# An adaLN RWKV attention stage with r in split products, k and v read from PSUM, and additions done by accumulating transfers

## The chip, the cores and the metric

The kernel runs on one core of a Trainium2 chip. The metric is device time in microseconds for one execution. Engines: TensorE (PE in the rows, its weight loads PEld), VectorE (DVE), ScalarE (ACT), GpSimd (POOL) and SyncE (SP), which issues the DMAs of the kernel before.

## The reference

A transformer block on x of shape (8, 1024, 512). First the attention, an RWKV time mix:

```python
h = layernorm(x) * (1 + ca) + sa                 # modulation by a conditioning vector, per batch
xx = h shifted by one token
k = (h*mk + xx*(1-mk)) @ Wk.T ; v = (h*mv + xx*(1-mv)) @ Wv.T ; sr = sigmoid((h*mr + xx*(1-mr)) @ Wr.T)
# scan over time t, per channel, with the state (aa, bb, pp), pp a running maximum
q  = max(pp, u + k_t);  y_t = (exp(pp-q)*aa + exp(u+k_t-q)*v_t) / (exp(pp-q)*bb + exp(u+k_t-q))
q2 = max(pp + w, k_t);  aa = exp(pp+w-q2)*aa + exp(k_t-q2)*v_t ;  bb = the same with 1 for v_t ;  pp = q2
x = x + ga * ((sr * y) @ Wo.T)
```

Then a feed-forward stage on the first 2048 tokens (gelu(h @ w1) @ w2, weighted, gated, added to x). The change does not touch that stage.

## The kernel before

The attention runs in 16 steps s of 512 tokens, two to a batch (h = 0, 1). Channels lie on partitions, time along the free dimension. Each step has two halves u of 256 channels (tiles of 128 x 2 x 512). A program written out by hand gives each engine its order; semaphores alone tie the engines together, and `over_batches` runs batch 0, a loop, and the last batch.

In a step, VectorE takes statistics of the x tile two steps ahead (`stats`, `aggregate`, `neg_mean_rstd`); ScalarE normalises it (`rstd_of`, `normalise`); TensorE transposes it into `misc` (two PSUM banks, shared with the out projection); ScalarE applies the modulation (`modulate`) into `hT`. For k, v and r (m = 0, 1, 2) ScalarE multiplies `hT` by the mix vector (`mixprods`) and VectorE adds the shifted part (`add_shifted`) into `mix[m]`. For k and v the mix is cut into a leading part in fp32r (`mix_leading` on ScalarE) and the rest (`mix_rest` on VectorE), and the product is made of three fp32r matmuls: hi by hi, hi by lo, lo by hi. r is one fp32 matmul for each tile of weights; such a matmul stands in the trace as two records.

`project` writes into `proj[m]`, one pair of PSUM banks each for k, v and r. ScalarE copies k and v into SBUF (`evacuate_kv`) and takes r (`evacuate_r`). VectorE scans the running maximum over k and subtracts it (`running_max`, into `kp`); ScalarE makes the weights by exponentials (`state_weights`: e1, ha; `output_weight`: gw); VectorE scans the denominator states, multiplies v (`weighted_values`), scans the numerator states, forms gw*v (`weighted_output`), adds states (`denominator`, `numerator`), multiplies 1 + exp(-r) into the denominator (`full_denominator`). ScalarE inverts that by a logarithm and an exponential (`log_den`, `inverse`), and VectorE multiplies (`output`) into `yT`.

TensorE multiplies yT of the step before by `wo_ga`, the out weights scaled by the batch's gate; VectorE makes `wo_ga` once a batch (`gate_projection`) and adds the product to x in `xres` (`residual`). SyncE loads x for that and stores the sum.

## Time and profile before

| what | value |
|---|---|
| time, median of 3 runs | 1645.86 us (1644.88 to 1646.19) |
| the profiled execution: its time and its span | 1645.78 us, 1644.0 us |
| TensorE busy over the span | 1580.9 us, 96% |
| VectorE busy | 1076.0 us, 65% |
| ScalarE busy | 917.8 us, 56% |
| GpSimd busy | 8.3 us, 1% |

The attention takes the first 900 us or so, the feed-forward stage the rest. Shares of the whole span mix the two, so stretches of the attention have to be read by themselves. Matmul records overlap: what a matmul costs is the distance from one start to the next, not its duration. The same holds, by some 0.1 us, for VectorE and ScalarE.

### The profile page before, as it was taken

What the parts mean: (1) busy time and instruction counts of PE and PEld (TensorE: products, weight loads), DVE (VectorE), ACT (ScalarE), POOL (GpSimd) and SP (SyncE); (2) the same over time, 40 slices, a digit from 0 to 9 for tenths busy, and PEclk for the clock granted to TensorE, in tenths of its full rate; (3) what the DMA queues carried; (4) which work ended last, traced back from release to release, by engine and by line L of the source; (5) the groups of instructions that cost most, each with busy time, mean ns of one, the idle gap of its engine ahead of it and who ended that gap; (6) DMA issues with size and microseconds to landing.
All of it is one profiled execution on the core that took longest, in us unless ns stands there. A gap on an engine that the chain in (4) does not pass through costs nothing. (4 is left out here: it accounts for less than half of the span.)

```text
span 1644.0 us, 17248 instructions
## 1 busy us (share of the span) xinstructions
PE 1580.9 (96%) x6085; PEld 1113.7 (68%) x6085; DVE 1076.0 (65%) x1409; ACT 917.8 (56%) x1251; POOL 8.3 (1%) x14
## 2 busy tenths in 40 slices
PE   5989999999999999999999599999999999999997
PEld 3655666566665666565663488888888888888886
DVE  4899999999999999999894643232323332333336
ACT  4787887878878888888862562232323232222221
POOL 0000000000000000000000000000000000000000
PEclk9999999999999999999999799999999999999999
DMA  7001221112211122111311401010000000000212
GB/s 282 26 8 52 84 77 56 53 51 83 77 33 58 69 83 77 32 51 51 109 52 71 159 26 52 1 50 2 26 26 26 27 26 26 26 26 3 87 51 102
DMA packets 48277, 93.62 MB, mean 57 GB/s; under 512 B 3892, under 2 KB 3912, under 8 KB 48224
## 3 DMA queue, kind: packets, MB, share of 16 engines
q1 hardware_dynamic: 48224, 92.88, 16.3%
q8 instruction: 37, 0.61, 0.2%
q14 instruction: 16, 0.13, 0.0%
HBM read 71.87 MB, written 21.00 MB: 56 GB/s over the span
## 5 line engine op out<-in xcount | busy, mean ns | idle before, releaser
L1083 ACT ACTIVATE h_raw<-up 128x512 f32<-128x512 f32 x128 | 76.5, 597 | 470.0 <-PE up L1175 469.3
L1244 DVE TENSOR_TENSOR h_lo<-h_raw,h_hi 128x512 fp32r<-128x512 f32 x128 | 88.4, 692 | 242.3 <-ACT h_hi L1088 242.3
L528 PE MATMUL proj<-whole,wT 128*128 128x512 f32 x512 | 225.0, 593 | 2.0 <-DVE whole L707 2.0
L1254 DVE TENSOR_TENSOR y<-down,y 128x512 f32<-128x512 f32 x128 | 88.3, 691 | 211.7 <-PE down L1193 211.7
L546 PE MATMUL misc<-wo_ga,yT 128*128 128x512 f32 x512 | 225.1, 593 | 1.4 <-DVE wo_ga L794 1.4
L523 PE MATMUL proj<-mix_hi,wT_hi 128*128 128x512 f32 x512 | 215.5, 421 | 6.8 <-DVE mix_lo L714 6.8
L1173 PE MATMUL up<-xT_hi,w_hi 128*128 128x512 f32 x512 | 201.0, 393 | 5.1 <-issue 3.8
L524 PE MATMUL proj<-mix_lo,wT_hi 128*128 128x512 f32 x512 | 203.1, 397 | 0.0
L525 PE MATMUL proj<-mix_hi,wT_lo 128*128 128x512 f32 x512 | 203.1, 397 | 0.0
L1191 PE MATMUL down<-w_hi,h_hi 128*128 128x512 f32 x512 | 199.5, 390 | 0.9 <-ACT h_raw L1115 0.9
L1175 PE MATMUL up<-xT_hi,w_lo 128*128 128x512 f32 x512 | 200.1, 391 | 0.0
L1174 PE MATMUL up<-xT_lo,w_hi 128*128 128x512 f32 x512 | 199.9, 391 | 0.0
L1193 PE MATMUL down<-w_hi,h_lo 128*128 128x512 f32 x512 | 199.4, 389 | 0.0
L1192 PE MATMUL down<-w_lo,h_hi 128*128 128x512 f32 x512 | 199.4, 389 | 0.0
L546 PEld LDWEIGHTS misc<-wo_ga,yT 128*128 128x128 f32 x512 | 96.6, 190 | 119.0 <-issue 115.1
L528 PEld LDWEIGHTS proj<-whole,wT 128*128 128x128 f32 x512 | 97.2, 190 | 112.3 <-issue 107.0
L707 DVE SCALAR_TENSOR_TENSOR whole<-hT,one_less_mix,whole 128x512 f32<-128x512 f32 x192 | 134.9, 746 | 11.9 <-ACT whole L346 11.8
L346 ACT ACTIVATE whole<-hT,chan 128x512 f32<-128x512 f32 x192 | 123.9, 711 | 2.5 <-DVE mix_lo L714 2.5
L523 PEld LDWEIGHTS proj<-mix_hi,wT_hi 128*128 128x128 f32 x512 | 96.8, 189 | 39.9 <-DVE mix_lo L714 12.9
L1173 PEld LDWEIGHTS up<-xT_hi,w_hi 128*128 128x128 f32 x512 | 96.5, 189 | 27.3 <-issue 4.4
L524 PEld LDWEIGHTS proj<-mix_lo,wT_hi 128*128 128x128 f32 x512 | 96.9, 189 | 25.6 <-issue 4.8
L525 PEld LDWEIGHTS proj<-mix_hi,wT_lo 128*128 128x128 f32 x512 | 96.5, 189 | 23.5
(123 smaller groups left out, 2207.9 us busy)
## 6 DMA issues: line engine op xcount, KB each, us to landing
xin<-in_x SPq DMA_DIRECT2D x16, 1024.0 KB, 5.4
xres<-in_x SPq DMA_DIRECT2D x16, 1024.0 KB, 7.4
ffn_wraw<-in_w SPq DMA_DIRECT2D x16, 1024.0 KB, 5.4
out<-xres SPq DMA_DIRECT2D x15, 1024.0 KB, 4.7
x<-out SPq DMA_DIRECT2D x4, 1024.0 KB, 7.3
out<-y SPq DMA_DIRECT2D x16, 256.0 KB, 2.0
y<-out SPq DMA_DIRECT2D x3, 1024.0 KB, 12.0
whole<-in_wmod SPq DMA_DIRECT2D x1, 2048.0 KB, 14.5
```

The lines of the kernel that those rows point to most:

```text
L523: nc.tensor.matmul(proj[m][:, i], hi, mix_hi[:, m, c], start=(c == 0), stop=False)
L524: nc.tensor.matmul(proj[m][:, i], hi, mix_lo[:, m, c], start=False, stop=False)
L525: last = nc.tensor.matmul(proj[m][:, i], lo, mix_hi[:, m, c], start=False, stop=(c == CT - 1))
L528: last = nc.tensor.matmul(proj[m][:, i], per["wT"][:, m - SPLIT, c, d * P:(d + 1) * P], mix[m][:, c], start=(c == 0), stop=(c == CT - 1))
L546: last = nc.tensor.matmul(misc[:, t % 2], yT[:, h, c, t * P:(t + 1) * P], wo_ga[:, c], start=(c == 0), stop=(c == CT - 1))
L707: nc.vector.scalar_tensor_tensor(out=mix[m][:, c], in0=hT[:, c, 0:ST], scalar=per["one_less_mix"][:, m, c:c + 1], in1=mix[m][:, c], op0=AL ...
L1173: nc.tensor.matmul(up[:, f], hi, xT_hi[:, c, ts], start=(c == 0), stop=False)
L1174: nc.tensor.matmul(up[:, f], hi, xT_lo[:, c, ts], start=False, stop=False)
L1175: last = nc.tensor.matmul(up[:, f], lo, xT_hi[:, c, ts], start=False, stop=(c == CT - 1))
L1191: nc.tensor.matmul(down[:, t], hi, w2_hi[:, q, f], start=(f == 0), stop=False)
L1192: nc.tensor.matmul(down[:, t], hi, w2_lo[:, q, f], start=False, stop=False)
L1193: last = nc.tensor.matmul(down[:, t], lo, w2_hi[:, q, f], start=False, stop=(f == FT - 1))
```

## The change

- r is made of split products like k and v (SPLIT = 3); `mix_lo` takes the place of `mix` in memory, so `mixprods` waits until the step before has made that product.
- VectorE reads k and v from PSUM; `evacuate_kv` is gone, and TensorE may write k again when `kp` is made, v again when both products with v are.
- The numerator add becomes a DMA that GpSimd issues, adding the numerator states into `num`; `output` waits for it.
- SyncE copies x to the output in DRAM, VectorE multiplies the out projection by the gate, and GpSimd issues DMAs that add the product into the output. `wo_ga` and `gate_projection` are gone.
- The order changes: TensorE transposes the step after next, and makes the second half's k, ahead of the first half's r. VectorE's and ScalarE's orders are written anew, with a gw for each half; the low part of v (`mix_rest(s + 1, 1)`) stands ahead of the running max.
- The denominator is still multiplied on VectorE and inverted on ScalarE, with `inverse` right behind `log_den`.

```diff
-SPLIT = 2
+SPLIT = 3
...
-        mix_lo = sb("mix_lo", [P, SPLIT, CT, ST], F32R)
-        whole = sb("whole", [P, 2, CT, ST])
-        mix = [whole[:, 0], whole[:, 1], whole[:, 1]]
+        whole_at = nc.sbuf_base
+        whole = sb("whole", [P, SPLIT, CT, ST])
+        mix_lo = nc.alloc_sbuf_tensor_at("mix_lo", [P, SPLIT, CT, ST], F32R, offset=whole_at)
+        mix = [whole[:, 0], whole[:, 1], whole[:, 2]]
...
-            def residual(step, wait_stored):
-
-                if wait_stored:
-                    sp.wait_ge(out_stored, step * 16)
-                sp.dma_start(xres[:], x_rows[bass.ds(step, 1)].rearrange("o p t c -> (o p) t c")
-                             ).then_inc(xres_loaded, 16)
-                sp.wait_ge(res_ready, step * 4 + 4)
-                sp.dma_start(out_rows[bass.ds(step, 1)].rearrange("o p t c -> (o p) t c"), xres[:]
-                             ).then_inc(out_stored, 16)
+            def residual(step, half, second):
+
+                if second:
+                    sp.wait_ge(out_stored[1], step * 16)
+                sp.dma_start(out_tokens[bass.ds(step, 1)], x_tokens[bass.ds(step, 1)]).then_inc(x_copied[half], 16)
...
-                    if not first and h == 0:
-
-                        sp.wait_ge(wo_ready, b * 4)
+                    if not first and h == 1:
+
+                        sp.wait_ge(res_ready, b * 8)
                         load_gate(b)
...
+            def add_states(u, p, q, old):
+                st = state[:, p]
+
+                if old:
+                    pool.wait_ge(num_added, u * 16)
+                pool.wait_ge(n2_ready, u + 1)
+                pool.wait_ge(num_state, u * 2 + 2)
+                pool.dma_start(num[:, q], st[:, 1, :, 0:ST], accum_op=ALU.add).then_inc(num_added, 16)
+
+            def add_to_out(step):
+                pool.wait_ge(x_copied[step % 2], step // 2 * 16 + 16)
+                for t in range(0, TT_, 2):
+                    pool.wait_ge(res_ready, step * 4 + t + 2)
+                    pool.dma_start(out_rows[step, :, t:t + 2], xres[:, t:t + 2], accum_op=ALU.add
+                                   ).then_inc(out_stored[t // 2], 16)
+
+            for s in range(STEPS):
+                for p in range(2):
+                    add_states(s * 2 + p, p, p, s * 2 + p > 0)
+                if s > 0:
+                    add_to_out(s - 1)
+            step = STEPS - 1
+            pool.wait_ge(x_copied[1], B * 16)
+            for t in range(TT_):
+                pool.wait_ge(res_ready, step * 4 + t + 1)
+                pool.dma_start(out_rows[step, :, t], xres[:, t], accum_op=ALU.add).then_inc(out_stored[t // 2], 16)
+            for half in range(2):
+                pool.wait_ge(out_stored[half], (step + 2) * 16)
...
-                if m == 0 and old:
-
-                    act.wait_ge(mixlo_ready, s * 2 * SPLIT - 2)
-                if m == 1 and old:
-
-                    act.wait_ge(in_psum[2], s * 2)
-                if m == 2:
-
-                    act.wait_ge(mixlo_ready, s * 2 * SPLIT + 4)
+                if old:
+
+                    act.wait_ge(in_psum[m], s * 2)
...
                     if ahead:
-                        modulate(s + 1, nb, range(0, 2), False)
+                        modulate(s + 1, nb, range(CT), False)
+                        mixprods(s + 1, 0, range(CT), True)
                     evacuate_r(u, behind)
                     if ahead:
-                        mixprods(s + 1, 0, range(0, 2), True)
-                    log_den(u)
-                    evacuate_kv(u + 1, 1, 0, True)
-                    if ahead:
-                        modulate(s + 1, nb, range(2, 4), False)
-                    inverse(u)
-                    if ahead:
-                        mixprods(s + 1, 0, range(2, 4), True)
+                        mix_leading(s + 1, 0)
+                    log_den(u, 0)
+                    inverse(u, 0)
                     state_weights(u + 1, 1)
-                    if ahead:
-                        mix_leading(s + 1, 0, True)
-                    evacuate_kv(u + 1, 1, 1, behind)
+                    output_weight(u + 1, 1, 1, behind)
                     if ahead:
                         mixprods(s + 1, 1, range(CT), True)
-                    output_weight(u + 1, 1, True)
-                    if ahead:
-                        mix_leading(s + 1, 1, True)
                     if not last:
                         rstd_of(s + 2)
+                        normalise(s + 2, h)
                     evacuate_r(u + 1, True)
                     if ahead:
-                        evacuate_kv(u + 2, 0, 0, True)
+                        mix_leading(s + 1, 1)
+                    log_den(u + 1, 1)
+                    inverse(u + 1, 1)
+                    if ahead:
                         mixprods(s + 1, 2, range(CT), True)
-                    log_den(u + 1)
-                    if not last:
-                        normalise(s + 2, h)
-                    inverse(u + 1)
-                    if ahead:
                         state_weights(u + 2, 0)
-                        evacuate_kv(u + 2, 0, 1, True)
-                        output_weight(u + 2, 0, True)
+                        mix_leading(s + 1, 2)
+                        output_weight(u + 2, 0, 0, True)
...
-                        pe.wait_ge(res_ready, s * 4 - 9 + c)
+                        pe.wait_ge(res_ready, s * 4 - 8)
...
-                        pe.wait_ge((k_ready, v_ready, r_taken)[m], u)
+                        pe.wait_ge((kp_ready, n2_ready, r_taken)[m], u)
+                        if m == MV:
+                            pe.wait_ge(e2v_ready, u)
...
-            pe.wait_ge(wt_lo_ready, 8)
+            pe.wait_ge(wt_lo_ready, 12)
             project(0, 0, 0, 0, range(0, 1), False)
             pe.wait_ge(mod1_ready, 2)
             project(0, 0, 0, 0, range(1, 2), False)
-            pe.wait_ge(wt_even, 4)
-            pe.wait_ge(wt_odd, 4)
+            pe.wait_ge(wt_even, 2)
+            pe.wait_ge(wt_odd, 2)
+            pe.wait_ge(hT_ready, 4)
+            transposes(1, 1, range(0, 2), False)
+            project(0, 0, 1, 1, range(0, 1), True)
+            transposes(1, 1, range(2, 4), False)
             project(0, 0, 0, 0, range(2, 3), False)
...
-                    if ahead:
-                        if first:
-
-                            pe.wait_ge(hT_ready, s * 4 + 4)
-                        if first and h == 1:
-
-                            pe.wait_ge(gates_taken, 3)
-                        transposes(s + 1, 1 - h, range(0, 2), not first)
-                    project(s, h, 1, u + 1, range(0, 1), True)
-                    if ahead:
-                        transposes(s + 1, 1 - h, range(2, 4), not first)
+                    behind = not (first and h == 0)
                     project(s, h, 1, u + 1, range(1, 3), True)
-                    behind = not (first and h == 0)
                     if behind:
                         out_project(s - 1, b - 1 + h, 1 - h, range(0, 2), ahead)
                     else:
@@ -638,17 +617,28 @@
                     if behind:
                         out_project(s - 1, b - 1 + h, 1 - h, range(2, 4), ahead)
                     if ahead:
-                        project(s + 1, 1 - h, 0, u + 2, range(1, 3), True)
+                        project(s + 1, 1 - h, 0, u + 2, range(1, 2), True)
+                    if not last:
+                        if first and h == 0:
+                            pe.wait_ge(gates_taken, 3)
+                        transposes(s + 2, h, range(0, 2), behind)
+                    if ahead:
+                        project(s + 1, 1 - h, 1, u + 3, range(0, 1), True)
+                    if not last:
+                        transposes(s + 2, h, range(2, 4), True)
+                    if ahead:
+                        project(s + 1, 1 - h, 0, u + 2, range(2, 3), True)
             over_batches(pe, batch)
...
-                dve.wait_ge(k_ready, u + 1)
+                dve.wait_ge(in_psum[0], u + 1)
...
-                                                 kb[:, i], st[:, 0, i, 0:1], ALU.add, ALU.max
+                                                 proj[0][:, i], st[:, 0, i, 0:1], ALU.add, ALU.max
                                                  ).then_inc(max_ready, 1)
                 dve.wait_ge(max_ready, u * 2 + 2)
-                nc.vector.tensor_tensor(kp[:], kb[:], st[:, 0, :, 0:ST], ALU.subtract).then_inc(kp_ready, 1)
+                nc.vector.tensor_tensor(kp[:], proj[0][:], st[:, 0, :, 0:ST], ALU.subtract).then_inc(kp_ready, 1)
...
-                dve.wait_ge(v_ready, u + 1)
+                dve.wait_ge(in_psum[1], u + 1)
                 dve.wait_ge(den_state, u * 2 + 2)
-                nc.vector.tensor_tensor(ha[:], ha[:], vb[:, q], ALU.mult).then_inc(e2v_ready, 1)
+                nc.vector.tensor_tensor(ha[:], ha[:], proj[1][:], ALU.mult).then_inc(e2v_ready, 1)
+                dve.wait_ge(gw_ready, u + 1)
+                nc.vector.tensor_tensor(num[:, q], gw[:, q], proj[1][:], ALU.mult).then_inc(n2_ready, 1)
...
-            def numerator(u, p, q):
-                dve.wait_ge(n2_ready, u + 1)
-                dve.wait_ge(num_state, u * 2 + 2)
-                nc.vector.tensor_tensor(vb[:, q], vb[:, q], state[:, p, 1, :, 0:ST], ALU.add).then_inc(num_ready, 1)

             def output(u, p, q, h, s, wait_free):
                 if wait_free:

                     dve.wait_ge(o_in_psum, s * 4 - 4)
-                dve.wait_ge(num_ready, u + 1)
+                dve.wait_ge(num_added, u * 16 + 16)
                 dve.wait_ge(inv_ready, u + 1)
-                nc.vector.tensor_tensor(yT[:, h, 2 * p:2 * p + 2], vb[:, q], gw[:], ALU.mult).then_inc(y_ready, 1)
-
-            def gate_projection(b):
-
-                dve.wait_ge(o_in_psum, b * 8)
+                nc.vector.tensor_tensor(yT[:, h, 2 * p:2 * p + 2], num[:, q], gw[:, q], ALU.mult).then_inc(y_ready, 1)
+
+            def residual(step, b, ts, old):
+
                 dve.wait_ge(gate_loaded, b * 16 + 16)
-                for c in range(CT):
-                    nc.vector.tensor_tensor(wo_ga[:, c], per["wT"][:, MO - SPLIT, c], gate[:], ALU.mult
-                                            ).then_inc(wo_ready, 1)
-
-            def residual(step, ts):
-
                 for t in ts:
                     dve.wait_ge(o_in_psum, step * 4 + t + 1)
-                    dve.wait_ge(xres_loaded, step * 16 + 16)
-                    nc.vector.tensor_tensor(xres[:, t], misc[:, t % 2], xres[:, t], ALU.add).then_inc(res_ready, 1)
+                    if old and t % 2 == 0:
+
+                        dve.wait_ge(out_stored[t // 2], step * 16)
+                    nc.vector.tensor_tensor(xres[:, t], misc[:, t % 2], gate[:], ALU.mult).then_inc(res_ready, 1)
...
+            mix_rest(0, 2, (0, 2))
...
-                    if not last:
-                        stats(s + 2, h, b * 16 + 32, range(0, 3), True)
                     denominator_states(u, 0)
                     weighted_values(u, 0)
+                    numerator_states(u, 0)
+                    denominator(u, 0, 0)
+                    if ahead:
+                        add_shifted(s + 1, 0, range(CT))
                     if not last:
-                        stats(s + 2, h, b * 16 + 32, range(3, TT_), True)
-                    weighted_output(u, 0)
-                    denominator(u, 0)
-                    numerator_states(u, 0)
-                    full_denominator(u)
+                        stats(s + 2, h, b * 16 + 32, range(0, 2), True)
+                    full_denominator(u, 0)
                     state_start(u + 1, 1, h)
-                    numerator(u, 0, 0)
                     running_max(u + 1, 1)
-                    if h == 1:
-                        gate_projection(b)
-                    if ahead:
-                        add_shifted(s + 1, 0, range(0, 2))
+                    if ahead:
+                        mix_rest(s + 1, 0, (0, 2))
                     output(u, 0, 0, h, s, not first)
-                    if ahead:
-                        add_shifted(s + 1, 0, range(2, 4))
                     if not last:
-
+                        stats(s + 2, h, b * 16 + 32, range(2, TT_), True)
                         dve.wait_ge(bn_ready, s * 4 + 12)
                     denominator_states(u + 1, 1)
                     if not last:
                         aggregate()
-                    if ahead:
-                        mix_rest(s + 1, 0, (0,))
                     weighted_values(u + 1, 1)
-                    if ahead:
-                        mix_rest(s + 1, 0, (2,))
-                    numerator_states(u + 1, 1)
-                    if ahead:
-                        add_shifted(s + 1, 1, range(CT))
-                    if behind:
-                        residual(s - 1, range(0, 2))
-                    if ahead:
-                        mix_rest(s + 1, 1, (0, 2))
                     if not last:
                         neg_mean_rstd(s + 2, True)
-                    weighted_output(u + 1, 1)
+                    numerator_states(u + 1, 1)
+                    denominator(u + 1, 1, 1)
+                    if behind:
+                        residual(s - 1, b - 1 + h, range(0, 2), not first)
+                    if ahead:
+                        add_shifted(s + 1, 1, range(CT))
+                    full_denominator(u + 1, 1)
                     if ahead:
                         state_start(u + 2, 0, 1 - h)
-                        add_shifted(s + 1, 2, range(0, 1))
-                    denominator(u + 1, 1)
-                    if ahead:
-                        add_shifted(s + 1, 2, range(1, 2))
-                    full_denominator(u + 1)
-                    if ahead:
-                        add_shifted(s + 1, 2, range(2, 4))
-                    numerator(u + 1, 1, 1)
-                    if ahead:
+                        mix_rest(s + 1, 1, (0, 2))
                         running_max(u + 2, 0)
-                    output(u + 1, 1, 1, h, s, not first)
                     if behind:
-                        residual(s - 1, range(2, 4))
+                        residual(s - 1, b - 1 + h, range(2, 4), not first)
                     else:
                         gates()
+                    if ahead:
+                        add_shifted(s + 1, 2, range(CT))
+                    output(u + 1, 1, 1, h, s, not first)
+                    if ahead:
+                        mix_rest(s + 1, 2, (0, 2))
             over_batches(dve, batch)
```

## Rows read from the trace of the kernel before

**Rows 1.** Stretch of two steps: length, busy time (instructions) per engine, clock, DMA share, GB/s.

```profile
core 0: us, PE busy (x) PEld busy (x) DVE busy (x) ACT busy (x) POOL busy (x), PEclk, DMA share, GB/s
...
283.27:387.46 104.19, 103.49 (x354) 63.55 (x353) 99.59 (x126) 86.23 (x112) 0.00 (x0) 1.00 0.18 63
```

**Rows 2.** Timeline of SyncE's queue: loads of x (start us, us, engine, line, operation).

```profile
334.87 0.37 SPq L209 DMA_DIRECT2D xin<-in_x  x1
...
387.46 0.37 SPq L209 DMA_DIRECT2D xin<-in_x  x1
```

**Rows 3.** Groups of the two-step stretch: count | busy us, mean ns | idle before, releaser.

```profile
L523 PE MATMUL proj<-mix_hi,wT_hi 128*128 128x512 f32 x65 | 27.4, 421 | 0.7 <-DVE mix_lo L714 0.7
...
L356 ACT ACTIVATE mix_hi<-whole 128x1024 fp32r<-128x1024 f32 x8 | 8.3, 1054 | 6.4 <-DVE whole L707 6.4
...
L802 DVE TENSOR_TENSOR xres<-misc,xres 128x512 f32<-128x512 f32 x8 | 5.1, 683 | 0.0
L669 DVE BATCH_NORM_STATS2 bn<-xin 128x6 f32<-128x512 f32 x8 | 5.1, 682 | 0.0
...
L366 ACT ACTIVATE k_bufs<-proj 128x1024 f32<-128x1024 f32 x4 | 4.0, 1005 | 0.0
...
L794 DVE TENSOR_TENSOR wo_ga<-wT,gate 128x512 f32<-128x512 f32 x4 | 2.5, 684 | 0.0
```

**Rows 4.** Timeline of TensorE, 288 to 308 us.

```profile
288.49 7.03 PE L528 MATMUL proj<-whole,wT 128*128 128x512 f32 x16
...
295.36 7.03 PE L546 MATMUL misc<-wo_ga,yT 128*128 128x512 f32 x16
...
302.93 0.39 PE L523 MATMUL proj<-mix_hi,wT_hi 128*128 128x512 f32 x1
...
307.59 0.39 PE L525 MATMUL proj<-mix_hi,wT_lo 128*128 128x512 f32 x1
```

**Rows 5.** Timeline of VectorE: one instruction of the first step, then 338 to 364 us.

```profile
72.69 1.20 DVE L773 SCALAR_TENSOR_TENSOR out_weight<-r_bufs,out_weight 128x1024 f32<-128x1024 f32 x1
...
338.71 2.46 DVE L734 TENSOR_TENSOR_SCAN state<-w,state,k_bufs 128x512 f32<-128x512 f32 x2 [0.86 <-ACT k_bufs L366]
341.20 1.23 DVE L738 TENSOR_TENSOR k_bufs<-k_bufs,state 128x1024 f32<-128x1024 f32 x1
...
348.54 2.46 DVE L745 TENSOR_TENSOR_SCAN state<-state_bufs,state 128x512 f32<-128x512 f32 x2
350.91 0.36 DVE L674 BATCH_NORM_AGGREGATE mv<-bn 128x2 f32<-128x6 f32 x4
...
356.93 2.71 DVE L707 SCALAR_TENSOR_TENSOR whole<-hT,one_less_mix,whole 128x512 f32<-128x512 f32 x4
359.56 1.28 DVE L802 TENSOR_TENSOR xres<-misc,xres 128x512 f32<-128x512 f32 x2
360.76 2.35 DVE L714 TENSOR_TENSOR mix_lo<-whole,mix_hi 128x1024 fp32r<-128x1024 f32 x2
363.03 0.15 DVE L682 SCALAR_TENSOR_TENSOR nmr<-mv,rstd 128x4 f32<-128x4 f32 x1
```

**Rows 6.** Timeline of ScalarE, 342 to 361 us.

```profile
342.46 0.72 ACT L385 ACTIVATE state_bufs<-k_bufs,neg_w 128x512 f32<-128x512 f32 x1 [0.29 <-DVE k_bufs L738]
...
345.88 1.04 ACT L393 ACTIVATE state_bufs<-state_bufs 128x1024 f32<-128x1024 f32 x1
...
350.52 2.55 ACT L346 ACTIVATE whole<-hT,chan 128x512 f32<-128x512 f32 x4
...
354.33 1.15 ACT L405 ACTIVATE out_weight<-out_weight,log_cap 128x1024 f32<-128x1024 f32 x1
...
360.64 0.28 ACT L309 ACTIVATE lnv<-mv,eps 128x4 f32<-128x4 f32 x1
```

**Rows 7.** DMA issues by line: count, KB each, median us from issue to landing.

```profile
out<-xres SPq DMA_DIRECT2D x15, 1024.0 KB, 4.7
...
out<-y SPq DMA_DIRECT2D x16, 256.0 KB, 2.0
y<-out SPq DMA_DIRECT2D x3, 1024.0 KB, 12.0
```

More of the change, by code:

```diff
@@ L94, in attention @@
         chan_rows = state_bufs[0:5 * CT, 0, 0, 0:P]
-        w_raw = [t[:].rearrange("p a b c -> p (a b) c") for t in (k_bufs, vb, r_bufs)] + [wo_ga[:]]
-        wmod1 = whole[:].rearrange("p m c t -> p (m c t)").rearrange("p (k n) -> p k n", k=CT)
+        w_raw = [t[:].rearrange("p a b c -> p (a b) c") for t in (gw, num, kp_er)] + [yT[:, 0]]
+        wmod1 = whole[:, 0:2].rearrange("p m c t -> p (m c t)").rearrange("p (k n) -> p k n", k=CT)
         wmod_ga = yT[:, 1]
@@ L99, in attention @@
         mod_rows = ha[0:B, 0:2, :]
-        gate_rows, gate_abs = wo_ga[0:B, 0:2, :], wo_ga[0:B, 2:4, :]
+        gate_rows, gate_abs = xres[0:B, 0:2, :], xres[0:B, 2:4, :]
         pair1 = state[:, 1].rearrange("p a i t -> p (a i t)")
@@ L195, in attention @@
         out_rows = out.rearrange("(s t p) c -> s p t c", t=TT_, p=P)
+        x_tokens = io["x"].rearrange("(s t) c -> s t c", t=ST)
+        out_tokens = out.rearrange("(s t) c -> s t c", t=ST)
         block = ctx.enter_context(nc.Block())
@@ L265, in batch @@
                     if not (first and h == 0):
-                        residual(s - 1, not first)
+                        residual(s - 1, 1 - h, not first)
             batch(0, True, 2)
@@ L272, in _ @@
             batch(B - 1, False, 0)
-            step = STEPS - 1
-            sp.wait_ge(out_stored, step * 16)
-            sp.dma_start(xres[:], x_rows[step]).then_inc(xres_loaded, 16)
-            for t in range(TT_):
-                sp.wait_ge(res_ready, step * 4 + t + 1)
-                sp.dma_start(out_rows[step, :, t], xres[:, t]).then_inc(out_stored, 16)
-            sp.wait_ge(out_stored, (step + TT_) * 16)
+            residual(STEPS - 1, 1, True)
         @block.gpsimd
@@ L545, in out_project @@
                     for c in range(CT):
-                        last = nc.tensor.matmul(misc[:, t % 2], yT[:, h, c, t * P:(t + 1) * P], wo_ga[:, c],
+                        last = nc.tensor.matmul(misc[:, t % 2], yT[:, h, c, t * P:(t + 1) * P],
+                                                per["wT"][:, MO - SPLIT, c],
                                                 start=(c == 0), stop=(c == CT - 1))
@@ L650, in _ @@
                 last.then_inc(mod2_rows_in_psum, 1)
-            pe.wait_ge(v_ready, STEPS * 2)
+            pe.wait_ge(n2_ready, STEPS * 2)
+            pe.wait_ge(e2v_ready, STEPS * 2)
             pe.wait_ge(mod2_rows_ready, 2)
@@ L758, in numerator_states, with denominator, full_denominator @@
                                                  ALU.mult, ALU.add).then_inc(num_state, 1)
[L760 to L766 removed]
+            def denominator(u, p, q):
                 dve.wait_ge(n2_ready, u + 1)
[L768 to L770 removed]
+                nc.vector.tensor_tensor(gw[:, q], gw[:, q], state[:, p, 2, :, 0:ST], ALU.add).then_inc(den_ready, 1)
+            def full_denominator(u, q):
                 dve.wait_ge(er_ready, u + 1)
                 dve.wait_ge(den_ready, u + 1)
[L773 removed]
+                nc.vector.scalar_tensor_tensor(out=gw[:, q], in0=er, scalar=1.0, in1=gw[:, q], op0=ALU.add,
                                                op1=ALU.mult).then_inc(full_den_ready, 1)
[L776 to L779 removed]
             def output(u, p, q, h, s, wait_free):
@@ L948, in _ @@
             modulation_rows(mod2_ps, SCALE2, mod2_ready)
-            residual(STEPS - 1, range(TT_))
+            residual(STEPS - 1, B - 1, range(TT_), True)
 def ffn(nc, io, per, out):
```

74 lines of the change are left out of this document (24 added, 50 removed).

## The prediction

> **What bounds the kernel now.** I read the table of stretches first. In two steps of attention in the middle of the run, TensorE is busy 103.49 of 104.19 us at a granted clock of 1.00 (the upper of its two levels, 2.4 GHz), VectorE 99.59 and ScalarE 86.23 [rows 1]. So TensorE sets the pace, VectorE is only 4.6 us behind it, and ScalarE has room. The mean step is 52.1 us. SyncE's timeline shows that steps alternate: from 334.87 to 387.46 a step takes 52.59 us, so its neighbour takes 51.60 [rows 1, 2]. The groups of that stretch say why: TensorE waits only 0.7 us there, for mix_lo from VectorE [rows 3], and the step in which that can happen is the one in which VectorE also scales the four tiles of wo_ga (2.5 us, [rows 3]).
>
> **TensorE's work.** The timeline of TensorE gives the price of the two kinds of product. The r projection of one half is 8 whole fp32 matmuls; each stands as two records, and the 16 records take 6.87 us from 288.49 to the start of the next group at 295.36 [rows 4]. Split products come one every 0.233 us (20 spacings from 302.93 to 307.59, [rows 4]). In split form a half of r is 8 x 3 = 24 of them, 5.59 us. That saves 1.28 us a half, 2.56 a step, on the engine that has no slack. The out projection stays whole. The order changes between groups, but there are four switches from whole (or transposes) to split products per step in either order, so switching adds nothing. TensorE's floor is then 51.60 - 2.56 = 49.04 us a step.
>
> **VectorE's work.** Removed per step: two numerator adds of 128x1024, and half of the wo_ga scaling. Added: two subtractions for the low part of r. In the timeline a 128x1024 subtraction costs 2.27 / 2 = 1.135 us from start to start [rows 5], and I take the numerator add, an operation of the same kind and size, at 1.14. Net: -2 x 1.14 - 1.25 + 2 x 1.135 = -1.26. From 99.59 / 2 = 49.8 VectorE goes to 48.5 us a step. The residual stays one two-input instruction of a PSUM tile.
>
> **Reads from PSUM.** Two scans and three 128x1024 operations per half now read k or v from PSUM. A 128x512 operation on PSUM (the residual) takes 683 ns, the same on SBUF (wo_ga) 684 [rows 3]: I add nothing. The bounds come from ScalarE's copies of 128x1024, 1005 ns from PSUM and 1054 from SBUF [rows 3]: 49 ns an instruction either way, 0.5 us a step for the ten. The Trainium skill speaks against it here: its page "VectorE: DVE Perf Modes", section on the TRN2 errata, gives VectorE a fixed 120 cycles for a PSUM source and 58 for SBUF, 62 cycles at 0.96 GHz or 65 ns. By that the ten instructions would cost 0.65 us a step and the sum would lose up to 10 us; the row shows no such difference for the residual, and no row shows a scan from PSUM.
>
> **ScalarE's work.** Four evacuations of about 1.005 us go, two 1.054 us roundings of r come [rows 3]: 2 us a step less on an engine with 8.9 us to spare. Worth nothing directly; what counts is its order, next.
>
> **Walking the new order.** Take the new VectorE order with the spacings of [rows 5]: a pair of scans 2.37 (scans with the subtraction of the running max 2.49 + 1.14 = 3.63), four shifted adds 2.63, two residuals 1.20, two subtractions 2.27; two statistics 1.28 from 5.1 / 8 each [rows 3]. Two waits come out.
> (a) neg_mean_rstd now stands right behind weighted_values of the second half. From the end of kp, ScalarE needs 342.46 to 346.92 for the state weights (4.46), 350.52 to 355.48 for four mix products and the output weight (4.96), and the two small instructions of rstd (0.28 and a like one, 0.5 by estimate) [rows 6]: 9.9 us. VectorE comes there after 2.27 + 1.14 + 1.28 + 2.37 + 0.3 + 2.28 = 9.6. A wait of 0.3 to 0.5.
> (b) mix_rest of r needs ScalarE's rounding behind the state weights: 4.46 + 1.05 = 5.5 us after kp; VectorE arrives after 1.20 + 2.63 + 1.14 = 5.0. A wait of 0.5 to 0.6.
> Behind (b) stand the next step's scans, and TensorE's r product waits for the same tile and for the last two transposes, which need ScalarE's modulate behind an output weight of some 2.4 us. Following it on, modulate frees the first bank about 2 us after VectorE's step begins, TensorE reaches that point at nearly the same time, so it adds a bubble but no longer cycle. VectorE's cycle is 48.5 + 1.1 = 49.6, TensorE's 49.04; I take 49.7 for handovers. PSUM is held longer, but there is room: k's bank is released by kp some 4 us before TensorE wants it, v's about 4 us (first half) and 12 us (second).
>
> **The accumulating transfers.** Per step GpSimd issues two 512 KB adds into num and two into out; SyncE issues one 1 MB copy of x to out where it issued a load and a store. Behind GpSimd's wait for the scans stand only its own later adds, in the order in which their inputs come. What matters is the time from the end of the numerator scans to output. In the first half VectorE has meanwhile 1.14 + 2.63 + 1.28 + 1.14 + 0.15 + 3.63 + 2.27 = 12.2 us of other work, in the second 1.14 + 1.20 + 2.63 + 1.14 + 0.15 + 2.27 + 3.63 + 1.20 + 2.63 = 16.0. No transfer issued by GpSimd and no accumulation is in the trace. From below: 256 KB land in 2.0 us and 1 MB in 4.7 [rows 7], so 512 KB in some 2.9. From above: 12.0, where three 1 MB transfers are queued together [rows 7]. I take 4.7 + 2.9 = 7.6 (both operands read, so as 1 MB, behind half a load of x): hidden. The adds into out have most of a step.
>
> **Start and end.** The prologue now has transposes and the second half's k ahead of the first r, and a third matrix to split; the first full denominator stands at 72.69 [rows 5] and waits for that r. A group of k is 5.6 us and the extra rounding and subtraction of r 2.1 + 2.3, part of it beside waits that are there anyway: +4 (0 to 8). At the end four adds of 256 KB through GpSimd take the place of stores of 2.0 us [rows 7]: +2 (0 to 8).
>
> **The sum.** There are 32 halves, so 15.5 steps from first to last r. 15.5 x (52.1 - 49.7) = 37 us less, 6 more: -31. The profiled execution took 1645.78 us (span 1644.0 and 1.8 around it), 0.08 from the median of 1645.86. Forecast: 1614 us. A difference of 0.2%, 3.3 us, is about what a measurement of this kernel can tell from no change.
>
> **Rivals.**
> - *The adds into num land late* (slower). Place: output of both halves. The step gains 2.4 us, so with a latency L above 12.2 it gives back L - 12.2, and above 16.0 also L - 16.0; it turns slower from L = 14.6. For: software issues the transfer, it reads its destination too, and the first half's add falls beside SyncE's load and copy of x. Against: 12.0 is the longest of the rows, for six times the bytes. At L = 17 the step is 49.7 + 5.8 = 55.5, the time 1645.8 + 15.5 x 3.4 + 6 = 1704. Chance 0.13.
> - *VectorE locks GpSimd out.* If descriptors can't be written while VectorE works, which it does in 99.59 of 104.19 us [rows 1], the add starts only when VectorE stops at output: 7.6 us twice a step, 15.5 x 12.8 + 6 = 204 us more, 1850. The Trainium skill, "SBUF — State Buffer", section on the two separate sides, tells of such a lock on the shared port; it ties it to VectorE's 2-port modes, which two-input fp32 operations don't have. No row shows it. Chance 0.03.
> - *More waits on VectorE than I walked*: TensorE and VectorE are within 2% of each other, and each handover that slips is a stall. With 1 us more a step, 50.7, the time is 1645.8 - 21.7 + 6 = 1630; to about 1642 with start and end at their bounds. Chance 0.22.
> - *The gain is eaten* (within 0.2%): a step of 51.7 or so, from several waits like (a) that find no cover, or L near 14.6. Chance 0.06.
> - The forecast, steps of 49.0 to 50.2: at the lower end 1645.8 - 47.4 + 3 = 1601, at the upper 1645.8 - 29.5 + 8 = 1624. Chance 0.56.
>
> The forecast and the third rival hold 0.78, all faster; no change 0.06; slower 0.16. A range from 1601 to 1644 holds about 0.8; the likeliest case alone is 1601 to 1624.
>
> **What would show it.** SyncE's loads of x follow each other every 49.7 us, without the alternation. Under r's line TensorE has split products 0.233 apart. VectorE waits before neg_mean_rstd and before the subtraction of r's low part, about half a us each, and not before output; a wait before output that ends with num's transfer shows the first rival, and the DMA view gives L. Instructions that read k and v from PSUM last as long as before (scans 1.27, products 1.22). The prediction is wrong if L exceeds 12 us, if the scans slow down on PSUM, or if TensorE waits for r's low part by more than 1 us a step.

## The result, and the profile after

The changed kernel takes 1616.13 us (median of 4 runs, 1613.3 to 1617.75) against 1645.91 for the kernel before: a ratio of 0.9815, 95% interval 0.9803 to 0.9828. It is faster by 30 us; the forecast was 1614. The profiled execution took 1617.75 us, with a span of 1615.9.

First the table of stretches, for two steps in the middle, as [rows 1]:

```profile
core 0: us, PE busy (x) PEld busy (x) DVE busy (x) ACT busy (x) POOL busy (x), PEclk, DMA share, GB/s
322.33:421.19 98.86, 98.84 (x386) 69.29 (x385) 97.01 (x122) 83.79 (x109) 9.77 (x8) 1.00 0.42 88
```

SyncE's queue over the same stretch (compare [rows 2]):

```profile
322.33 0.39 SPq L206 DMA_DIRECT2D xin<-in_x  x1
...
371.79 0.38 SPq L206 DMA_DIRECT2D xin<-in_x  x1
372.52 0.53 SPq L217 DMA_DIRECT2D out<-in_x  x1
...
421.19 0.38 SPq L206 DMA_DIRECT2D xin<-in_x  x1
```

Two steps take 98.86 us where they took 104.19, and the two are alike: 49.46 and 49.40. TensorE is busy 98.84 of them, VectorE 97.01, which is 48.5 a step. The VectorE waits that the view lists for the stretch, by what it waited for (us in total, times, longest):

```profile
DVE mix_lo L704 <- ACT mix_hi L362: 1.0, 2, 0.5
DVE nmr L672 <- ACT rstd L327: 0.4, 2, 0.2
```

Each stands once a step, 0.5 and 0.2 us. There is no wait before output. Groups of the stretch that read PSUM (compare [rows 3]), then GpSimd's timeline, then the DMA issues:

```profile
L724 DVE TENSOR_TENSOR_SCAN state<-w,state,proj 128x512 f32<-128x512 f32 x8 | 9.8, 1268 | 0.1
L741 DVE TENSOR_TENSOR state_bufs<-state_bufs,proj 128x1024 f32<-128x1024 f32 x5 | 6.0, 1208 | 0.2
L778 DVE TENSOR_TENSOR xres<-misc,gate 128x512 f32<-128x512 f32 x8 | 5.1, 682 | 0.0
```

```profile
376.43 1.22 POOL L288 DMA_DIRECT2D num<-state  x1 [12.84 <-DVE state L749]
398.71 1.22 POOL L288 DMA_DIRECT2D num<-state  x1 [21.06 <-DVE state L749]
404.09 1.22 POOL L294 DMA_DIRECT2D out<-xres  x1 [4.16 <-issue]
```

```profile
num<-state POOLq DMA_DIRECT2D x32, 512.0 KB, 5.1
...
out<-xres POOLq DMA_DIRECT2D x30, 512.0 KB, 5.7
```

The add of the first half is issued at 376.43 and lands 6.7 us later (the view of that window alone); VectorE comes to output at 387.85, so 4.7 us are to spare. The add of the second half lands in 5.1.

**Where the 28 us of the span came from.** Four marks divide both executions. Before:

```profile
29.50 0.17 DVE L698 COPY mod<-modT 128x8 f32<-128x8 f32 x1
...
876.43 1.23 DVE L773 SCALAR_TENSOR_TENSOR out_weight<-r_bufs,out_weight 128x1024 f32<-128x1024 f32 x1
...
902.53 0.69 DVE L802 TENSOR_TENSOR xres<-misc,xres 128x512 f32<-128x512 f32 x1 [2.74 <-PE misc L546]
```

After (L759 is the full denominator, L778 the residual, the last row the FFN's first load):

```profile
31.15 0.17 DVE L688 COPY mod<-modT 128x8 f32<-128x8 f32 x1
...
81.96 1.23 DVE L759 SCALAR_TENSOR_TENSOR out_weight<-kp_er,out_weight 128x1024 f32<-128x1024 f32 x1
...
841.56 1.22 DVE L759 SCALAR_TENSOR_TENSOR out_weight<-kp_er,out_weight 128x1024 f32<-128x1024 f32 x1
...
872.16 0.69 DVE L778 TENSOR_TENSOR xres<-misc,gate 128x512 f32<-128x512 f32 x1 [2.74 <-PE misc L531]
...
877.77 1.77 SPq L999 DMA_DIRECT2D y<-out  x4
```

- Up to the copy of mod: +1.65. The code is alike here; the 16 modulation products took 9.91 us in this execution, 8.49 in that of before and 7.03 in one of experiment e6. In the other runs that share this code the copy comes at 27.8 to 30.9. This part is chance.
- From there to the first full denominator: 50.81 against 43.19 (72.69 in [rows 5]), +7.6. In e2, e3, e6, e9 and e10, which all have the changed kernel's order here, it is 50.8 to 51.0.
- First to last full denominator: 759.6 against 803.7, -44.1.
- On to the end of the last residual: 31.3 against 26.8, +4.5.
- On to the FFN's first load, at 905.66 before: 4.9 against 2.4, +2.5.

The sum is -27.9. The middle gained more than the whole; start and end gave 16 back, 1.65 of it by chance.

### The profile page after: what moved, and what is told of

The parts are those of the page before. It is cut to its first block and busy times, and to the rows that moved or that the text cites. A ratio compares the mean times of both kernels' runs of the same rounds, so it can differ in the third digit from the quotient of the medians.

```text
span 1615.9 us, 17612 instructions
## 1 busy us (share of the span) xinstructions
PE 1546.9 (96%) x6341; PEld 1160.4 (72%) x6341; DVE 1055.2 (65%) x1379; ACT 898.9 (56%) x1221; POOL 87.4 (5%) x80
## 5 line engine op out<-in xcount | busy, mean ns | idle before, releaser
L509 PE MATMUL proj<-mix_hi,wT_hi 128*128 128x512 f32 x768 | 318.9, 415 | 3.3 <-DVE mix_lo L704 3.3
L510 PE MATMUL proj<-mix_lo,wT_hi 128*128 128x512 f32 x768 | 304.7, 397 | 0.0
L511 PE MATMUL proj<-mix_hi,wT_lo 128*128 128x512 f32 x768 | 304.6, 397 | 0.0
L531 PE MATMUL misc<-wT,yT 128*128 128x512 f32 x512 | 226.5, 596 | 3.2 <-DVE xres L778 3.2
L531 PEld LDWEIGHTS misc<-wT,yT 128*128 128x128 f32 x512 | 97.6, 191 | 115.5 <-issue 112.9
L509 PEld LDWEIGHTS proj<-mix_hi,wT_hi 128*128 128x128 f32 x768 | 145.0, 189 | 44.0 <-issue 7.3
L510 PEld LDWEIGHTS proj<-mix_lo,wT_hi 128*128 128x128 f32 x768 | 145.0, 189 | 39.2 <-issue 6.6
L511 PEld LDWEIGHTS proj<-mix_hi,wT_lo 128*128 128x128 f32 x768 | 144.8, 189 | 35.5
L704 DVE TENSOR_TENSOR mix_lo<-whole,mix_hi 128x1024 fp32r<-128x1024 f32 x96 | 113.0, 1219 | 8.8 <-ACT mix_hi L362 8.8
L1153 PEld LDWEIGHTS down<-w_hi,h_hi 128*128 128x128 f32 x512 | 96.1, 188 | 21.3 <-issue 1.3
```

The lines of the kernel that those rows point to most:

```text
L509: nc.tensor.matmul(proj[m][:, i], hi, mix_hi[:, m, c], start=(c == 0), stop=False)
L510: nc.tensor.matmul(proj[m][:, i], hi, mix_lo[:, m, c], start=False, stop=False)
L511: last = nc.tensor.matmul(proj[m][:, i], lo, mix_hi[:, m, c], start=False, stop=(c == CT - 1))
L531: last = nc.tensor.matmul(misc[:, t % 2], yT[:, h, c, t * P:(t + 1) * P], per["wT"][:, MO - SPLIT, c], start=(c == 0), stop=(c == CT - 1))
L1153: nc.tensor.matmul(down[:, t], hi, w2_hi[:, q, f], start=(f == 0), stop=False)
```

## The experiments

**e1: r whole again.**

```diff
-SPLIT = 3
+SPLIT = 2
...
-                        mix_leading(s + 1, 2)
...
-                    if ahead:
-                        mix_rest(s + 1, 2, (0, 2))
```

> The changed kernel with r as whole fp32 products again (its rounding, its subtraction and the third matrix to split are gone; all else stays). Theory (TensorE sets the step): r costs 1.28 us more a half, so SyncE's loads of x come every 49.43 + 2.4 = 51.8 us (51.6 to 52.0), VectorE is busy 48.5 - 2.3 = 46.2 us a step, and over 15.5 steps the time is about 37 us more, less some 5 at the start where the third matrix and r's low part stood in the way: 1648 (1640 to 1654), about the time of the kernel before. Rival (VectorE sets the step, its relief is what paid): VectorE has 2.3 us less to do, the step is 49.4 or shorter and the time 1613 or less.

Measured: 1641.29 us, 0.9975 (0.9966 to 0.9985) of the kernel before. Two steps, and VectorE's longest wait in them:

```profile
321.46:424.70 103.24, 103.24 (x353) 63.65 (x352) 92.67 (x118) 79.75 (x105) 9.76 (x9) 1.00 0.38 84
...
DVE out_weight L757 <- ACT kp_er L372: 7.2, 2, 3.6
```

VectorE has 4.3 us less to do in two steps and the step is 2.2 us longer: TensorE sets it. The step of 51.62 is the 51.60 that the prediction read as TensorE's floor before. All other edits together are worth 5.1 us without this one (the kernel before took 1646.34 beside it). Its start, for the account of the prediction below (copy of mod, first denominator scan, first full denominator):

```profile
27.89 0.17 DVE L686 COPY mod<-modT 128x8 f32<-128x8 f32 x1
...
61.52 2.46 DVE L733 TENSOR_TENSOR_SCAN state<-state_bufs,state 128x512 f32<-128x512 f32 x2 [4.45 <-ACT state_bufs L388]
...
75.19 1.22 DVE L757 SCALAR_TENSOR_TENSOR out_weight<-kp_er,out_weight 128x1024 f32<-128x1024 f32 x1 [1.41 <-ACT kp_er L372]
```

**e2: the numerator's add on VectorE.**

```diff
-                    add_states(s * 2 + p, p, p, s * 2 + p > 0)
...
+                    numerator(u, 0, 0)
                     output(u, 0, 0, h, s, not first)
...
```

> The changed kernel with the numerator's add as two VectorE instructions a step, each right before output, instead of GpSimd's accumulating transfers. Theory (TensorE is the floor at 49.04, VectorE 0.6 us behind it with its waits): VectorE goes from 48.5 to 50.8 us a step and becomes the bound; with its two waits (0.2 and 0.5) the step is 51.5 (50.9 to 51.9), TensorE idles some 2 us a step, and the time is 15.5 x 2.1 = 32 us more, 1648 (1639 to 1654). Rival (VectorE has room, the split of r alone brought the gain): the step stays at 49.4 to 49.7 and the time at 1616 to 1621.

Measured: 1640.2 us, 0.9961 (0.9947 to 0.9975).

```profile
330.17:432.30 102.13, 99.54 (x386) 69.09 (x385) 101.55 (x126) 84.00 (x109) 4.87 (x4) 1.00 0.26 64
```

The engines have changed places: VectorE is busy 101.55 of 102.13, TensorE idles 2.6. The step is 51.07. So the split of r without the relief of VectorE is worth as little as the relief without the split: 6.1 us against the same 1646.34.

**e3: v's low part behind the running max.**

```diff
-                        mix_rest(s + 1, 1, (0, 2))
                         running_max(u + 2, 0)
+                        mix_rest(s + 1, 1, (0, 2))
```

> The changed kernel with the two subtractions for v's low part moved behind the running max of the next step's first half (as no order constraint of the data forbids). In the trace of the changed kernel v's low part is there at 406.5, some 0.8 us before TensorE gets to v. Theory: it comes 3.6 us later, at 410.1, TensorE waits 2.8 us for it at first, VectorE can move ahead by the 1.1 us that it has at the full denominator, and the step is 51.2 (50.6 to 52.0): 15.5 x 1.8 = 28 us more, 1644 (1635 to 1656), the whole gain. Rival (the order buys nothing, since the state weights start 2.3 us earlier and the wait of 0.5 us for r's low part goes): step 49.0 to 49.6, time 1610 to 1619.

Measured: 1638.02 us, 0.9955 (0.9939 to 0.9972), a step of 50.88. Weight loads and VectorE waited, in two steps:

```profile
PEld proj L509 <- DVE mix_lo L704: 4.7, 2, 2.3
...
DVE out_weight L759 <- ACT kp_er L372: 3.6, 2, 1.8
```

No instruction was added; TensorE waits 2.3 us a step for v's low part, and VectorE waits later for TensorE's r. This order alone carries 22 of the 30 us.

**e4: the add into num three times.**

```diff
                 pool.dma_start(num[:, q], st[:, 1, :, 0:ST], accum_op=ALU.add).then_inc(num_added, 16)
+                pool.wait_ge(num_added, u * 48 + 16)
+                pool.dma_start(num[:, q], st[:, 1, :, 0:ST], accum_op=ALU.add).then_inc(num_added, 16)
+                ...
```

> The changed kernel with each add into num made three times, one behind the other (so the numerator is wrong by twice its state). It prices a late add. In the changed kernel an add lands 5.1 us after its issue, which follows the scans by some 0.7; three take about 18 us (17 to 19). VectorE has 12.2 us of other work before output in the first half and 16.0 in the second. Theory (the adds are hidden by that slack): output of the first half waits 18 - 12.2 = 5.8 us a step, that of the second up to 2, the step is 49.4 + 5.8 to 7.8 less the 0.7 of waits that fall away, 54.5 to 57, and the time 1616 + 15.5 x 6.3 = 1714 (1695 to 1735). Rival (something else than the transfer's own length lets output go, or the adds queue behind the other traffic): three adds cost less than 1 us a step (under 1632), or far more than 8 (over 1740).

Measured: 1786.43 us, 1.0854 (1.0836 to 1.0872). Late adds do cost, more than the theory said; the time is in the range that the rival gave for adds that queue behind other traffic (over 1740). Two steps and VectorE's only wait in them, then GpSimd and output in the first half:

```profile
426.09:548.66 122.57, 104.18 (x386) 71.42 (x385) 97.53 (x123) 83.76 (x109) 19.48 (x16) 0.92 0.53 105
...
DVE yT L772 <- DMA num<-state: 24.6, 4, 11.6
```

```profile
491.29 1.22 POOL L288 DMA_DIRECT2D num<-state  x1 [4.58 <-DVE state L753]
503.36 1.22 POOL L290 DMA_DIRECT2D num<-state  x1 [10.85 <-DMA num<-state]
508.83 1.22 POOL L292 DMA_DIRECT2D num<-state  x1 [4.26 <-DMA num<-state]
...
513.90 1.23 DVE L772 TENSOR_TENSOR yT<-num,out_weight 128x1024 f32<-128x1024 f32 x1 [11.27 <-DMA num<-state]
```

The first add of the three takes 12 us, the others 5.4 to 5.5 from issue to issue. SyncE's copy of x to out is issued at 491.24, since it waits for the late adds to out, and its load at 487.34: both 1 MB transfers run beside that add. The step is 61.3, and VectorE's rows fill it: 97.53 us of work and 24.6 of waiting for the adds are 122.1 of the 122.57. TensorE's granted clock, which was 1.00, is 0.92 over this stretch, in which TensorE's weight loads waited 9.7 us a step for a residual: from 521.07 to 530.26, in and behind such a wait, it is 0.50, the lower level of 1.2 GHz. VectorE waits for nothing of TensorE's here, so by these rows that costs no time. e8 tests whether the copy is what makes the first add long.

**e8: three adds, with SyncE's copy held back** until the first half's output is done (this replaces its wait for the stored rows).

```diff
-                    sp.wait_ge(out_stored[1], step * 16)
+                        sp.wait_ge(y_ready, step * 2 + 3)
```

> The kernel with the numerator's add made three times, with SyncE's copy of x to out issued only behind the first half's output, so that no copy runs beside the first half's adds. Theory (in the run with three adds the first add of a first half took 11.8 us, against 5.0 for the others, because it shared the DMA engines with SyncE's load and copy of 1 MB each): the first add lands in 6 to 7 us, the three end 17.5 us after the scans, output of the first half waits 5 to 6 us instead of 11.3, the step is 55 (54 to 56.5) instead of 61, the time 1700 (1685 to 1725). Rival (accumulating adds in a chain slow each other, whatever else moves): the first add still takes 11 to 12 us, the step stays at 60 to 62 and the time above 1770.

Measured: 1736.95 us, 1.0553 (1.0523 to 1.0584).

```profile
412.62:526.71 114.09, 101.89 (x386) 70.58 (x385) 95.78 (x120) 83.90 (x109) 19.04 (x16) 0.96 0.55 112
...
DVE yT L775 <- DMA num<-state: 17.4, 4, 8.7
```

```profile
416.25 1.22 POOL L291 DMA_DIRECT2D num<-state  x1 [4.67 <-issue]
424.15 1.22 POOL L293 DMA_DIRECT2D num<-state  x1 [6.68 <-DMA num<-state]
...
434.62 1.23 DVE L775 TENSOR_TENSOR yT<-num,out_weight 128x1024 f32<-128x1024 f32 x1 [6.97 <-DMA num<-state]
...
467.60 1.22 POOL L301 DMA_DIRECT2D out<-xres  x1 [4.57 <-issue]
477.34 1.22 POOL L291 DMA_DIRECT2D num<-state  x1 [8.52 <-issue]
...
469.81 2.45 DVE L756 TENSOR_TENSOR_SCAN state<-state_bufs,state 128x512 f32<-128x512 f32 x2
```

The direction is the theory's: the first add takes 7.9 us to the next issue instead of 12.1, output waits 7.0 instead of 11.3, and 49 us come back. The size was missed by 37 us, so adds that meet the copy are not the whole of e4. VectorE's rows say what holds the step: 95.78 us of work, 17.4 of waiting for the adds and 0.5 for ScalarE are 113.7 of 114.09, so it is the adds alone, and the clock, still at 0.96, is not waited for. The rows of the second step show what the theory left out. Its scans end at 472.26, but the first add into num is issued only at 477.34, 5.1 us later (0.7 in the changed kernel, 1.3 in the step before). Nothing in the program makes it wait that long; what ends then is the add to out ahead of it on GpSimd, which was issued at 467.60, fell beside SyncE's load at 468.25 and landed after 9.5 us. Output waits 8.7 us in that step.

**e9: the add twice.** The edit is that of e4 with one repeat.

> The changed kernel with each add into num made twice, one behind the other (the numerator is wrong by its state). The runs with three adds put a lone add at 5.0 us, one beside the end of SyncE's transfers at 6.7, one wholly beside them at 11.8, and 0.4 us from a landing to the next issue. Theory (a late add costs what exceeds the slack of 11.4 us between issue and output in the first half, and only SyncE's copy can make it longer; two adds end too early to push that copy): the first half's two adds end 6.7 + 0.4 + 5.1 = 12.2 us after the first issue, output waits 0.8 to 1.2 us, of which VectorE's other wait of 0.5 gives some back; the step is 49.8 (49.4 to 50.3), the time 1622 (1615 to 1630). Rival (the adds out to HBM and SyncE's copy slip with it, as with three adds, and the first add takes 11.8 again): wait of 6 us, step above 53, time above 1670.

Measured: 1622.59 us, 0.9858 (0.9842 to 0.9875). Its VectorE waits over two steps (320.47 to 420.00, 49.77 a step):

```profile
DVE yT L770 <- DMA num<-state: 1.1, 2, 0.6
DVE mix_lo L706 <- ACT mix_hi L364: 1.0, 2, 0.5
```

This is the break-even seen from the other side: twelve us of transfer make output wait 0.6, in one half, and cost 6 us in all. The wait for nmr is gone in exchange.

**e10: a plain copy into num.** The edit leaves out accum_op.

> The changed kernel with the transfer into num as a plain copy, not an accumulation (the numerator then lacks its weighted value). Theory (the transfer is hidden with 4.7 us to spare and more, so its length is worth nothing; accumulating has to read both operands): it lands in 3 to 4.5 us instead of 5.1, the step stays at 49.43, the time within 3 us of the changed kernel, 1613 to 1619. Rival (accumulation costs nothing, the time is that of writing the descriptors on GpSimd and of moving 512 KB): it lands in 4.8 to 5.2 us. Rival (the accumulation disturbs the loads or TensorE's clock): the time falls by over 5 us.

Measured: 1614.73 us, 0.9806 (0.9787 to 0.9826), the changed kernel's time. The loads of x come every 49.42 us.

```profile
num<-state POOLq DMA_DIRECT2D x32, 512.0 KB, 3.2
```

Accumulating costs the transfer 1.9 us, and the time nothing. The Trainium skill, "DMA: Bandwidth & Descriptors", section "Anatomy of one DMA — SWDGE (gpsimd) path", fits such transfers as 2.0 us plus the bytes at 436 GB/s; for 512 KB that is 3.2 us by estimate, and this run agrees in the second halves (3.1 to 3.2); in the first halves, beside SyncE's transfers, the copy takes 4.4 to 5.4. The accumulating transfer, at 5.1 in the second halves, doesn't follow it.

**e5: start and end in another order.**

```diff
-            add_shifted(0, 2, range(CT))
             aggregate()
-            mix_rest(0, 2, (0, 2))
             neg_mean_rstd(1, True)
+            add_shifted(0, 2, range(CT))
             state_start(0, 0, 0)
             running_max(0, 0)
+            mix_rest(0, 2, (0, 2))
...
                     weighted_values(u + 1, 1)
+                    if not ahead:
+                        residual(s - 1, b - 1 + h, range(0, 1), not first)
```

(TensorE's r and last transposes, and ScalarE's normalise and mix_leading of r, are exchanged in the start; the second tile's residual follows the numerator scans.)

> The changed kernel with its start and end put in another order, the middle as it is. Start: the first running max no longer stands behind the shifted add, the rounding and the subtraction for r, the second step's normalisation goes ahead of r's rounding, and TensorE does r before the last two transposes. End: in the last step the two residuals of the first tiles are done as soon as their products are there, ahead of the denominator. Theory (the start lost 9.3 us and the last step's end 4.5 us by order): the first full denominator comes at 78.7 instead of 81.96, TensorE's wait of 2.62 and 1.74 us shrinks to about 1, its wait of 3.17 us before the third product of step 14 goes, and the last step is 4.5 us shorter: 1608 (1605 to 1612). Rival (start and end are bound by TensorE's own work and the third matrix): within 3 us of the changed kernel, 1613 to 1619.

Measured: 1610.48 us, 0.9782 (0.9768 to 0.9797). TensorE in the changed kernel's start and at its end, then here at the end:

```profile
64.28 1.07 PE L489 MATMUL misc<-ident,xin 128*128 128x128 f32 x8 [2.62 <-ACT xin L332]
72.76 1.23 PE L489 MATMUL misc<-ident,xin 128*128 128x128 f32 x8 [1.74 <-ACT hT L344]
...
841.19 8.64 PE L531 MATMUL misc<-wT,yT 128*128 128x512 f32 x16 [3.17 <-DVE xres L778]
```

```profile
827.61 13.90 PE L531 MATMUL misc<-wT,yT 128*128 128x512 f32 x32
```

The three waits are gone, and the time is 5.7 us below the changed kernel's. The end gives 3.5 of it (last full denominator to the FFN's first load 32.7 instead of 36.2). The start gives only 1.7 (49.12 from the copy of mod to the first full denominator at 78.55, instead of 50.81), though 4.4 us of waits were taken from TensorE. The first denominator scan does come 3.0 us sooner behind the copy (35.46 instead of 38.42). But TensorE's last transposes, now behind r, let ScalarE's modulation wait, and VectorE waits for the mix products made from it, ahead of the denominator:

```profile
72.42 1.45 ACT L344 ACTIVATE hT<-misc,mod 128x512 f32<-128x512 f32 x2 [3.82 <-PE misc L489]
...
74.59 2.74 DVE L697 SCALAR_TENSOR_TENSOR whole<-hT,one_less_mix,whole 128x512 f32<-128x512 f32 x4 [1.30 <-ACT whole L356]
```

The full denominator at 78.55 matched the expectation only because this execution reached the copy of mod 1.7 us sooner.

**e6: modulation ahead.**

```diff
-                        modulate(s + 1, nb, range(CT), False)
+                        modulate(s + 1, nb, range(0 if first and h == 0 else 2, CT), False)
...
+                            modulate(s + 2, b + 1, range(0, 2), False)
                         output_weight(u + 2, 0, 0, True)
```

> The changed kernel with VectorE's small shift copy ahead of the subtraction for r's low part, and ScalarE's modulation of the first two tiles ahead of the output weight of the first half, so that the transposes find their bank free sooner. Theory (the 0.39 us between the step of 49.43 and the floor of 49.04 is TensorE's wait for that modulation, 1.2 us in two steps at its weight loads): step 49.0 to 49.1, time 1616 - 6 = 1610 (1607 to 1613). Rival (the 0.39 is in the switches between kinds of matmul, or VectorE with its two waits sets it): step 49.35 to 49.5, time 1614 to 1618.

Measured: 1614.72 us, 0.9811 (0.9796 to 0.9826), not told apart from the changed kernel. Waits of TensorE's weight loads for other engines in two steps, first in the changed kernel, then here:

```profile
PEld misc L489 <- ACT hT L344: 1.2, 4, 0.4
```

```profile
PEld misc L533 <- DVE xres L780: 0.9, 2, 0.6
PEld proj L511 <- DVE mix_lo L706: 0.9, 2, 0.5
```

The wait that was aimed at is gone, two others hold its place, and the step is 49.35 (nine steps from 219.45 to 663.59) instead of 49.42. The theory of 49.0 fell. VectorE's 48.5 us of work and 0.6 of waits leave little room below that, which speaks for the rival's second half; its first half, the switches between kinds of matmul, was not tested.

**e7: e5 and e6 together.**

> The changed kernel with both of the former edits: the order of start and end, and the modulation ahead. If the two gains are independent they add: 1616 - 8 - 6 = 1602 (1597 to 1608). If only start and end pay: 1608; if neither does: 1613 to 1618.

Measured: 1607.68 us, 0.9774 (0.9761 to 0.9788), the fastest version, 8.4 us below the changed kernel. What e6 adds to e5 lies within the intervals.

## Why the prediction was right, and where it was off

- **TensorE's floor.** Right. e1 shows the 51.60 itself. The split's 2.56 us a step came out as 2.2: the step stopped at 49.43, short of the floor of 49.04. That VectorE, following close behind, makes this rest is what e6 speaks for, but no run shows it alone.
- **VectorE's work.** Right: 48.5 predicted, 97.01 / 2 measured. e2 shows that this term decides as much as TensorE's.
- **Reads from PSUM.** Right at nothing: the scan from PSUM takes 1268 ns (1.27 was taken), the residual 682 (683 before). The 65 ns that the prediction estimated from the Trainium skill ("VectorE: DVE Perf Modes", section on the TRN2 errata) are not in these rows.
- **The two waits.** (b) 0.5 as walked, (a) 0.2 for 0.3 to 0.5. The bubble at the transposes is there too, 0.6 a step.
- **The accumulating transfers.** Hidden, as said. L was taken as 7.6. Counted from the end of the scans, as the slack of 12.2 is, it is 7.4 in the first half (0.7 to the issue, 6.7 to land) and 5.8 in the second. The rival of late adds had mechanism and price about right. With the times from scans to output that e8 shows (19.7 and 21.0 us in the two first halves, 17.0 and 16.6 in the second halves) its sum makes a step of 58.6, and 57.05 was measured; with those of e4's second step (23.5 and 16.5) it makes 61.5, and that step took 61.3. What it left out is that L does not stay what it was: late adds also delay SyncE's copy, which then lengthens the next add (e4), and an add to out that lands late holds up the add into num behind it (e8).
- **VectorE locks GpSimd out.** Refuted: an add issued at 376.43 lands in 6.7 us with VectorE busy throughout.
- **Start.** The step of the prediction that failed, by its size: "+4 (0 to 8)" against +7.6. Three pieces stood in it, 5.6 for the second half's k and 2.1 + 2.3 for r's rounding and subtraction, 10 in all, of which 6 was to hide "beside waits that are there anyway". Only 2.4 did. e1, which has the new order but no third matrix to split and no low part of r, takes 47.3 us from the copy of mod to the first full denominator (75.19 less 27.89): 4.1 more than the kernel before, 3.5 less than the changed one. The parting is rough, since VectorE waits 1.41 there for the whole r, which is 1.3 longer than the split one. The rounding and subtraction of r stood ahead of the first running max, where little hides them: in e1 the first denominator scan comes 33.6 us after the copy (61.52 less 27.89) instead of 38.4 (69.57 less 31.15). e5 gets 1.7 back by order.
- **End.** "+2 (0 to 8)" counted the four adds through GpSimd alone, and these took 2.5. The last step, where residuals now stand behind the denominator, was not walked: +4.5, of which e5 gets 3.5 back.
- **The sum** of 1614 is close partly by luck, because errors cancel: start and end cost 14.6 where 6 was taken, and the middle gained 44 where 37 was taken (the steps were 0.3 shorter than 49.7, and the last half shorter too).

## What to carry to other kernels

When two engines are within 5% of each other, as here, an edit on one of them alone can be worth almost nothing; price the pair, and expect each part to look useless when tried singly (5.1 and 6.1 us here, 30 together). The order on the second engine can count as much as its work: the two subtractions for v's low part, placed behind the running max, took 22 of those 30 us. And walk the first and last pass of a reordered loop by themselves, since there the work that hides a step is missing.

## What the hardware showed unexpectedly

- An accumulating SBUF-to-SBUF transfer of 512 KB through GpSimd lands in 5.1 us, a plain one in 3.2. Its issue holds GpSimd for 1.22 us, the plain one 0.77.
- GpSimd's next transfer starts only about when the former has landed (4.16 us of idle behind 1.22 of issue, against the 5.1 of landing), though no wait in the program holds it. Why is not shown.
- The same add takes 5 us alone, 6.7 beside the end of SyncE's two 1 MB transfers, and 11.8 wholly beside them. An add to out, 5.7 us at the median of the changed kernel, took 9.5 beside SyncE's load (e8).
